# Slice stage of a graph-and-slice-attention kernel: GpSimd's order, full-height bias products, who makes the last tile, and the order of the first steps

### What does this kernel compute?

```python
fx_mid = (x @ W_fx + b_fx).reshape(B, N, H, D).transpose(0, 2, 1, 3)
x_mid = (x @ W_x + b_x).reshape(B, N, H, D).transpose(0, 2, 1, 3)
slice_weights = softmax((x_mid @ W_slice + b_slice) / temp, axis=-1)     # H = 8 heads, G = 64 slices
slice_norm = slice_weights.sum(axis=2)
slice_token = einsum('bhnc,bhng->bhgc', fx_mid, slice_weights) / (slice_norm[..., None] + 1e-05)
q, k, v = slice_token @ W_q, slice_token @ W_k, slice_token @ W_v
attn = softmax(einsum('bhgc,bhkc->bhgk', q, k) * SCALE, axis=-1)
out_slice = einsum('bhgk,bhkc->bhgc', attn, v)
out_x = einsum('bhgc,bhng->bhnc', out_slice, slice_weights)
return out_x.transpose(0, 2, 1, 3).reshape(B, N, INNER) @ W_out + b_out
```

### Which lines change?

GpSimd's loop does the quotient of tile p-2 first, then the remainder of p-3, then the low rows of p+2. The quotient and remainder of the last tile are made by VectorE (`last_weights`), and VectorE takes the sum of the tile before the last ahead of the last tile's maximum. The bias product of the logits, and those of the middle stage, read operands of 128 rows, of which all but 3, 4 or 1 are zero; clearing them is added. A tensor_scalar of 8 columns becomes a tensor_tensor with a constant. At the start of the stage the first three normalisations and first two roundings come before the moments of the last five tiles, the clearing of `f_wp` on VectorE, and the clearing on GpSimd; tile 0 is loaded before the weights, the bias rows after tiles 1 to 3.

```diff
-        bxs = r.take([3, HG], BF16)
-        f_ones3 = r.take([3, TN], BF16)
+        bxs = r.take([P, HG], BF16)
+        f_ones16 = r.take([P, TN], BF16)
+        w_unit = r.take([TN, H])
-        bfx4 = r.take([PAIRS, HG])
+        bfx4 = r.take([P, HG])
-        bo = r.take([1, C])
+        bo = r.take([P, C])
-        nr4 = r.take([PAIRS, P])
+        nr4 = r.take([P, P])
...
@@ block.sync
-            sp.dma_start(wxs, wxs_dram).then_inc(slice_w_in, 16)
-            sp.dma_start(bxs, bxs_dram).then_inc(slice_w_in, 16)
...
-            for j in range(CT):
+            sp.wait_ge(x1_stored[0], 16)
+            load_f(0)
+            sp.dma_start(wxs, wxs_dram).then_inc(slice_w_in, 16)
+            for j in range(1, CT):
                 sp.wait_ge(x1_stored[j], 16)
                 load_f(j)
+            sp.wait_ge(f_ones, 1)
+            sp.dma_start(bxs[0:3], bxs_dram).then_inc(slice_w_in, 16)
             sp.dma_start(wq, W_q).then_inc(qk_in, 16)
             sp.dma_start(wk, W_k).then_inc(qk_in, 16)
+            for j in range(CT):
+                sp.wait_ge(x1_stored[j], 16 * CH)
+            for t in range(R, R + LAG):
+                load_f(t)
...
             for t in range(T):
-                sp.wait_ge(wl_ready, t + 1)
+                sp.wait_ge(wl_ready, min(t + 1, LAST))
+                if t == LAST:
+                    sp.wait_ge(mid_dve, BY_DVE["last_low"])
@@ block.gpsimd
-            pool.memset(f_ones3, 1.0)
+            pool.memset(bxs, 0.0).then_inc(f_ones, 1)
+            pool.memset(f_ones16, 1.0)
             pool.tensor_copy(ident16, ident[:, :])
-            pool.memset(f_first_row[:, 0:G], 1.0)
-            pool.memset(f_first_row[:, G:2 * G], 0.0)
+            pool.memset(w_unit, 1.0 / W_SCALE)
...
-            for cleared in (bfx4, wv_two, g_two, g_blocks, v_blocks, a_blocks):
-                pool.memset(cleared, 0.0).then_inc(mid_clear, 1)
...
             row_lows(0)
             row_lows(1)
-            for p in range(T + 3):
+            for cleared in (bfx4, wv_two, g_two, g_blocks, v_blocks, a_blocks, bo, nr4):
+                pool.memset(cleared, 0.0).then_inc(mid_clear, 1)
+            pool.memset(f_first_row, 0.0).then_inc(mid_clear, 1)
+            pool.wait_ge(mid_clear, 9)
+            pool.memset(f_first_row[0:1, 0:G], 1.0).then_inc(mid_clear, 1)
+            for p in range(T + 2):
+                if 2 <= p < T + 1:
+                    quotient(p - 2)
                 if p >= 3:
                     weight_lows(p - 3)
                 if p + 2 < T:
                     row_lows(p + 2)
-                if 2 <= p < T + 2:
-                    quotient(p - 2)
@@ block.tensor
-                pe.matmul(to, f_ones3, bxs, start=False, stop=True).then_inc(lg_done, 1)
+                pe.matmul(to, f_ones16, bxs, start=False, stop=True).then_inc(lg_done, 1)
@@ block.scalar
-            stds(CT * (CH - 1), T, 2)
-            act.wait_ge(f_ones, 1)
+            act.wait_ge(f_ones, 2)
             row_highs(0)
             row_highs(1)
+            stds(CT * (CH - 1), T, 2)
@@ block.vector
-            dve.memset(f_wp[96:P], 0.0).then_inc(wp_clear, 1)
...
-                c.link(dve.tensor_scalar(f_ss[:, j, :], f_sm[:, j, :], 1.0 / W_SCALE, None, ALU.mult))
+                c.link(dve.tensor_tensor(f_ss[:, j, :], f_sm[:, j, :], w_unit, ALU.mult))
...
-            moments(CT * (CH - 1), T)
+            def last_weights():
+                j = LAST % E_SLOTS
+                dve.wait_ge(rs_ready, T)
+                dve.wait_ge(wl_ready, T - E_SLOTS)
+                dve.tensor_tensor(f_w[:, j, :].rearrange("p (h g) -> p h g", h=H), f_e[:, j, :].rearrange("p (h g) -> p h g", h=H),
+                                  f_rs[:, j, :].unsqueeze(2).to_broadcast([TN, H, G]), ALU.mult).then_inc(mid_dve, 1)
+                dve.wait_ge(wh_ready, T)
+                dve.wait_ge(wT_in[LAST % R], 16 * (LAST // R))
+                dve.tensor_tensor(f_wl[:, LAST % R, :], f_w[:, j, :], f_wh[:, LAST % R, :], ALU.subtract).then_inc(mid_dve, 1)
+
+            dve.wait_ge(f_ones, 2)
             for t in range(X_SLOTS):
                 normed(t)
+            moments(CT * (CH - 1), T)
+            dve.memset(f_wp[96:P], 0.0).then_inc(wp_clear, 1)
             inverses(CT * (CH - 1), T, 2)
             for p in range(T + 1):
+                if p == LAST:
+                    sums(p - 1)
                 if p < T:
                     softmax(p)
-                if p >= 1:
+                if p >= 1 and p != LAST:
                     sums(p - 1)
...
+            last_weights()
```

More of the change, by code:

```diff
@@ L280, in bass_gnn_ffn_kernel @@
         ident16 = r.take([P, P], F16)
-        f_first_row = r.take([1, P])
+        f_first_row = r.take([P, P])
         f_in = r.take([TN, R, C])
@@ L377, in bass_gnn_ffn_kernel @@
                          "vw_low", "aT", "t0", "t1", "t2", "t3")
-        BY_DVE = counted("qkT", "g", "sn", "s0", "nr", "s2", "sT_low", "nr4", "sT_high", "tok_low", "tok_high", "gT_low", "gT_high",
+        BY_DVE = counted("qkT", "g", "last_quotient", "last_low", "sn", "s0", "nr", "s2", "sT_low", "nr4", "sT_high", "tok_low", "tok_high", "gT_low", "gT_high",
                          "vT_low", "vT_high", "a_sub", "a_r", "vw_high", "aT", "t0", "t1", "t2", "t3")
@@ L505, in load_f @@
                 load_rows(f_in[:, t % R, :], x1_dram[t], f_loaded[t % R])
-            for j in range(CT):
+            sp.wait_ge(x1_stored[0], 16)
+            load_f(0)
+            sp.dma_start(wxs, wxs_dram).then_inc(slice_w_in, 16)
+            for j in range(1, CT):
                 sp.wait_ge(x1_stored[j], 16)
                 load_f(j)
+            sp.wait_ge(f_ones, 1)
+            sp.dma_start(bxs[0:3], bxs_dram).then_inc(slice_w_in, 16)
             sp.dma_start(wq, W_q).then_inc(qk_in, 16)
             sp.dma_start(wk, W_k).then_inc(qk_in, 16)
+            for j in range(CT):
+                sp.wait_ge(x1_stored[j], 16 * CH)
+            for t in range(R, R + LAG):
+                load_f(t)
             sp.dma_start(wfx, W_fx.rearrange("(k p) c -> p k c", p=P)).then_inc(mid_w_in, 16)
-            sp.wait_ge(mid_clear, 6)
+            sp.wait_ge(mid_clear, 8)
             for k in range(PAIRS):
@@ L519, in _ @@
             sp.dma_start(wo, W_out.rearrange("(k p) c -> p k c", p=P)).then_inc(mid_w_in, 16)
[L520 to L524, removed]
+            sp.dma_start(bo[0:1], b_out.rearrange("(a c) -> a c", a=1)).then_inc(mid_w_in, 16)
             for t in range(T):
-                sp.wait_ge(wl_ready, t + 1)
+                sp.wait_ge(wl_ready, min(t + 1, LAST))
+                if t == LAST:
+                    sp.wait_ge(mid_dve, BY_DVE["last_low"])
                 sp.dma_start_transpose(w_tr[:, :, t * P:(t + 1) * P], f_wp[:, t % R].rearrange("p h c -> p (h c)")).then_inc(wT_in[t % R], 16)
@@ L1035, in logits @@
                         pe.matmul(to, f_xT[:, t % 2, a, kc, :], wxs[:, b, kc, :], start=(kc + a + b == 0), stop=False)
-                pe.matmul(to, f_ones3, bxs, start=False, stop=True).then_inc(lg_done, 1)
+                pe.matmul(to, f_ones16, bxs, start=False, stop=True).then_inc(lg_done, 1)
             def gather_slices(t):
-                pe.wait_ge(wl_ready, t + 1)
+                pe.wait_ge(wl_ready, min(t + 1, LAST))
+                if t == LAST:
+                    pe.wait_ge(mid_dve, BY_DVE["last_low"])
                 first, last_ = t == 0, t == LAST
@@ L1047, in gather_slices @@
                 last.then_inc(s_done, 1)
-            pe.wait_ge(f_ones, 1)
+            pe.wait_ge(f_ones, 2)
             pe.wait_ge(slice_w_in, 32)
@@ L1073, in _ @@
             pe.wait_ge(mid_w_in, 16 * (PAIRS + 5))
+            pe.wait_ge(mid_clear, 10)
             def turn_s(k, banks):
@@ L1330, in weight_highs @@
             def weight_highs(t):
-                act.wait_ge(fw_ready, t + 1)
+                act.wait_ge(fw_ready, min(t + 1, LAST))
+                if t == LAST:
+                    act.wait_ge(mid_dve, BY_DVE["last_quotient"])
                 if t == 0:
@@ L1368, in _ @@
                                ACT.Copy).then_inc(mid_act, 1)
-            act.wait_ge(mid_clear, 6)
+            act.wait_ge(mid_clear, 8)
             top_blocks("gT", (4, 5), g_blocks)
@@ L1783, in _ @@
                     dve.wait_ge(mid_pe, BY_PE["g"])
-                    dve.wait_ge(mid_clear, 6)
+                    dve.wait_ge(mid_clear, 8)
                     for part in (TOP, BOTTOM):
@@ L1799, in _ @@
             dve.wait_ge(mid_pe, BY_PE["nr_turned"])
-            dve.tensor_copy(nr4, ps[0:PAIRS, 1, 0:P]).then_inc(mid_dve, 1)
+            dve.tensor_copy(nr4[0:PAIRS], ps[0:PAIRS, 1, 0:P]).then_inc(mid_dve, 1)
             dve.wait_ge(mid_pe, BY_PE["sT_high"])
```

### What did one profiled run look like?

How to read it: one execution, slowest core, us unless ns; L and a number is a source line. 1 busy time by engine, 2 the same in 40 slices (tenths; PEclk the granted TensorE clock), 3 DMA queues, 4 the chain that set the end, 5 groups by cost and what they waited for, 6 DMA issues and landing times.

```text
span 664.0 us, 13547 instructions
## 1 busy us (share of the span) xinstructions
PE 610.4 (92%) x3806; PEld 444.9 (67%) x3806; DVE 366.9 (55%) x1029; ACT 277.1 (42%) x627; POOL 158.1 (24%) x223
## 2 busy tenths in 40 slices
PE   3988988999999999999999999999985999988893
PEld 2867967667777777777777666666642566656892
DVE  2749967786576667667422143323355777773331
ACT  2334646776676666666522011110113556542100
POOL 3183200001011011001112011101113787771241
PEclk9979989999999999999999999999996999998997
DMA  6233351201111111111117532123215455652362
GB/s 145 82 75 101 88 66 48 80 7 35 40 48 39 33 46 39 31 46 43 33 50 179 156 94 68 42 75 93 78 51 165 90 107 114 111 80 62 94 202 62
DMA packets 66968, 51.37 MB, mean 77 GB/s; under 512 B 35509, under 2 KB 62992, under 8 KB 66859
## 3 DMA queue, kind: packets, MB, share of 16 engines
q1 hardware_dynamic: 60555, 36.29, 22.3%
q0 software_dynamic: 6368, 14.51, 8.5%
HBM read 27.63 MB, written 16.54 MB: 67 GB/s over the span
## 4 chain that ended last, share of the span: by engine, by line
PE 75%; POOL 9%; issue 5%; DVE 4%; SPq 2%; DMA 2%; ACT 1%; POOLq 0%; DVEq 0%; ACTq 0%
PE ps L886 40%; PE ps L804 6%; PE ps L790 6%; PE ps L796 6%; PE ps L824 5%; PE ps L1143 5%; POOL adj L740 4%; POOL adj L747 3%; POOL adj L732 2%; DMA work<-in_x 2%; PE ps L780 1%; SPq L398 1%; PE ps L1035 1%; PE ps L840 1%; DVE work L1615 0%
## 5 line engine op out<-in xcount | busy, mean ns | idle before, releaser
L886 PE MATMUL ps<-y,adj 125*125 125x512 f16 x1250 | 302.0, 379 | 1.7 <-ACT adj L1204 1.7
L886 PEld LDWEIGHTS ps<-y,adj 125*125 (+1 forms) x1250 | 160.5, 136 | 76.7 <-ACT adj L1204 1.9
L1204 ACT ACTIVATE adj<-ps 128x500 f16<-128x500 f32 (+1 forms) x156 | 117.7, 758 | 58.6 <-PE ps L824 57.8
L1615 DVE SCALAR_TENSOR_TENSOR work<-ps,rcnt,work 125x256 f32<-125x256 f32 x100 | 48.2, 482 | 88.1 <-PE ps L886 64.6
L1446 DVE TENSOR_TENSOR work<-work,low_t 128x512 f16<-128x512 f16 x157 | 66.0, 420 | 23.9 <-PE ps L824 21.9
L1234 ACT ACTIVATE ps<-work 125x256 f32<-125x256 f32 x50 | 20.3, 406 | 124.1 <-DVE work L1615 124.1
L682 POOL DMA_DIRECT2D y_scratch<-work x24 | 12.9, 539 | 247.2 <-DVE work L1414 247.2
L824 PEld LDWEIGHTS ps<-work 128*128 128x128 f16 x628 | 49.4, 98 | 29.7 <-DVE work L1447 0.7
L1447 DVE TENSOR_TENSOR work<-work,key_t 128x500 f16<-128x500 f16 x157 | 64.6, 412 | 0.0
L824 PE MATMUL ps<-work 128*128 128x125 f16 x628 | 62.3, 221 | 0.1
L804 PE MATMUL ps<-wl,work 128*125 128x256 f32 x200 | 55.7, 403 | 4.7 <-DVE y L1414 4.3
(11 more groups left out here) (203 smaller groups left out, 720.5 us busy)
## 6 DMA issues: line engine op xcount, KB each, us to landing
work<-in_x SPq DMA_DIRECT2D x50, 112.0 KB
work<-xr_scratch SPq DMA_DIRECT2D x50, 112.0 KB
adj<-x_scratch SPq DMA_DIRECT2D x50, 112.0 KB
xr_scratch<-work POOLq DMA_DIRECT2D x25, 125.0 KB, 2.3
x_scratch<-work POOLq DMA_DIRECT2D x25, 125.0 KB, 2.2
out<-adj POOLq DMA_DIRECT2D x25, 125.0 KB, 2.2
y_scratch<-work POOLq DMA_DIRECT2D x24, 125.0 KB, 2.2
xr_scratch<-work SPq DMA_DIRECT2D x25, 112.0 KB
```

Of the source, the lines that this page charges most:

```text
L886: last = pe.matmul(ps[0:TN, j % AGG_BANKS[k], :], adj[0:TN, t, bass.ds(TN * n, TN)], y[0:TN, t, :], start=(t == 0), stop=(t == LAST))
L1204: act.activation(adj[:, :, bass.ds(g * SUB * D5, SUB * D5)].rearrange("p s (q d) -> p q s d", q=SUB), ps[:, BANK[q % GC], 0:SUB * KEYS].re ...
L1615: last = dve.scalar_tensor_tensor(out=o, in0=ps[0:TN, j % AGG_BANKS[k], half * C:(half + 1) * C], scalar=rcnt[0:TN, bass.ds(n, 1)], in1=o, ...
```

### How long did it take before?

| | us |
|---|---|
| median of 3 runs | 672.71 |
| lowest, highest run | 665.6, 674.98 |
| profiled execution: its time, its span | 665.85, 664.0 |
| slice stage in the span, first transpose to end of last gather | 503.35 to 603.6 |
| middle stage, then output products | 603.65 to 619.5, then to 651.2 |
| 518 to 587: PE, DVE, ACT, POOL busy | 67.9, 51.9, 39.3, 54.5 of 69 |

### Faster or slower?

The kernel now needs 0.9% more time.

The changed kernel took 671.97 us (median of 12 runs, 668.19 to 676.25), the kernel before 666.99 us (12 runs, 665.01 to 677.54). The ratio is 1.009, 95% interval 1.0059 to 1.0122: 0.9% slower. It is larger than the ratio of the two medians, 1.0075, because it leaves out executions of the kernel before in a second, slower state.

A forecast was written before the change was run, and what follows sets the result against it. It took GpSimd to bound the slice stage at 3.52 us a tile, TensorE nearly as full. Gains of 7 + 1.5 + 3.5 + 0.4, about 12.5 us of 672.7, gave 660 us, range 650 to 668.

The forecast's parts named there:

- steady tiles: Slice stage: a tile goes from 3.52 us to likeliest 3.2, 0.32 us over 22 tiles, 7 us gained.
- fuller bias products: TensorE in the slice stage: with 128 rows loads overlap products, 0.25 us a tile to go.
- start: Start of the slice stage: earlier first normalisation, limited by bias rows landing near 501.7, 1.5 us gained.
- end: Last bias product to last gather: 9.2 us becomes about 5.5 with VectorE's own last tile, 3.5 us gained.
- middle stage: Middle stage after the slice stage: fuller products give 0.4 us.
- The step that failed: GpSimd, slice stage: work between quotient and remainder removes the 0.74 us rounding wait, leaving 2.78 us a tile.
- The 0.35 us for taking turns: Slice stage: VectorE's normalisation and GpSimd take turns, costing GpSimd about 0.35 us a tile.
- The 3.20 us that the forecast gave a tile: Slice stage: likeliest period of a tile in the new order, 3.2 us against 3.52.
- The branch to slower: Slice stage: VectorE's normalisation waits for whole GpSimd operations, tile past 3.9 us, 676 us; any slower result, chance 0.04.
- The 3.15 us that the forecast gave TensorE: Slice stage: TensorE's need per tile once 128-row bias loads overlap the products, about 3.15 us.

### Why was the prediction wrong?

The forecast was 660 us, from 12.5 us of gains (steady tiles, which held the fuller bias products too, start, end, middle stage); the kernel became 0.9% slower, 671.97 us. The forecast counted from 672.7 us, the median of three runs; over twelve runs the kernel before takes 666.99 us. Of its four terms two had the wrong sign, the steady tiles (7 us gained forecast, 8.2 lost) and the start; the other two, together 3.9 us forecast, brought 5.8, of which about 1.3 are the clock.

**The main cause.** In the steady part of the slice stage a tile takes 3.93 us instead of 3.52, 8.2 us over the stage, because the quotient at the head of GpSimd's pass closes a ring of waits after two passes instead of three: remainder, gather, logits, maximum and sum, quotient, remainder, 7.85 us for two tiles. With GpSimd's order alone put back in the changed kernel it took 663.3 us instead of 671.97 and 3.52 us a tile; with the new order alone brought into the old kernel that took 674.83 us, ratio 1.0148, and 4.00 us a tile. With the order kept and TensorE's gather moved behind the logits, which opens the ring to three passes, it took 651.24 us and 3.07 us a tile. A second maximum on VectorE, 0.72 us in every tile, lengthened two tiles together by 0.72 us, not each of them.

**The step that failed** was: one whole tile of work now lies between quotient and remainder, so GpSimd's 0.74 us wait for ScalarE's rounding goes and 2.78 us plus 0.35 us remain. The first half is right, that wait is gone from the profile. The second half, some 3.1 us a tile, looked only at what ends a wait today. An engine's order also says what stands behind a wait: the quotient waits for a sum, and now the remainder of another tile, which TensorE needs for its next logits, stands behind it. The quotient's wait, 1.79 and 0.34 us in turn, 1.07 us a tile, took the place of the 0.74 us. A ring was not looked for. The 0.35 us for taking turns were mis-sized too: without its waits GpSimd spent 2.86 us a tile (3.93 less 1.07), 0.08 over the 2.78. The 3.20 us that the forecast gave a tile is near what the engines can do once the ring is open, 3.07 us.

**The branch to slower** was named, at 676 us, and had the wrong mechanism: VectorE's normalisation was to wait for whole GpSimd operations. In the changed kernel the normalisation took 0.376 us in the steady part and 0.377 before, and VectorE began it straight after the reciprocal. The branch's 3.9 us a tile and 8 us for the stage stand near the measured 3.93 and 8.2, but that is luck: they were worked out from another wait. It was given 0.04 with everything else that could make the kernel slower.

**The bias product with 128 rows.** Forecast 0.25 us a tile. From the first weight load of the logits to the first transpose it was 1.86 us before (550.94 to 552.80) and 1.62 us after (551.23 to 552.85), 0.24 us less. So the mechanism is there: the load of the bias weights now runs under the product before it. The timeline of the kernel before:

```profile
550.94 1.11 PEld L1035 LDWEIGHTS ps<-adj 128*125 128x125 f16 x6
```

The timeline of the changed kernel:

```profile
551.23 1.11 PEld L1041 LDWEIGHTS ps<-adj 128*125 128x125 f16 x6
...
552.42 0.14 PEld L1042 LDWEIGHTS ps<-adj 128*125 128x125 bf16 x1
...
552.85 0.39 PE L1031 MATMUL ps<-adj 125*128 125x125 f16 x4
```

With GpSimd's old order it bought nothing in the steady tiles, 3.52 us with 128 rows and with 3, because TensorE was not what bound them. In the new order the product is a part of the ring: two tiles took 7.99 us with 3 rows and 7.85 with 128. The 3.15 us that the forecast gave TensorE for a tile follow from no row shown there; with the ring open the tiles took 3.07 us, so TensorE needs no more than that.

**The start.** Forecast 1.5 us gained, measured 0.3 us lost at the first logits product (504.94 against 504.61). From the end of the second graph layer to the first row maximum it was 13.37 and 13.36 us in two executions with the old start, and 13.65 to 15.92 us in the five with the new start whose square roots stood ahead of the copy: no gain in any. The 15.92 us hold a VectorE normalisation that took 3.55 us. That the bias rows would land late was foreseen (transpose at 502.32). Overlooked was ScalarE's queue: its copy of the transposes stood behind square roots that waited 2.33 us for moments (the sums behind the last five tiles' variances) that the change had moved back on VectorE. With the roots behind the copy, in one execution, the distance from transpose to logits fell from 2.6 to 1.26 us, and those 13.65 us fell to 12.85.

**The end.** Forecast 3.5 us gained, measured 4.0 (11.96 us from the last maximum to the middle stage before, 7.92 after). About 1.3 us of it is the clock, which the forecast did not count: the last gather took 2.77 us before (600.86 to 603.63) and 1.49 us after (606.48 to 607.97), with a granted clock of 0.74 from 591 to 604 us before and 1.00 from 600 to 608 us after. The chain that was forecast, from the last bias product to the last gather, went from 9.2 to 6.4 us instead of 5.5 (9.2 less 5.5 is 3.7, of which the forecast took 3.5). Of the missing 0.9 us, 0.85 lie in one 8-column operation of VectorE that took 1.02 us beside GpSimd instead of 0.17. So the total is right in part by luck.

**The middle stage.** Forecast 0.4 us gained, measured 1.74. The chain of waits of the kernel before over a pair of its products (line 1095 is the 4-row bias product):

```profile
606.73 0.41 PE ps L1095 x2
607.15 0.64 PE ps L1094 x4
```

The same chain of the changed kernel (line 1104 is that product with 128 rows):

```profile
611.08 0.22 PE ps L1104 x2
611.30 0.45 PE ps L1103 x4
```

Each product of few rows took 0.19 us more than the full one, and the full products that follow it another 0.19 us. There are four such products in this chain (4.29 us before, 2.95 after), and the 1-row bias product later adds 0.4 us in the same way; together they are nearly all of the 1.74 us. The forecast gave its 0.4 us without a working. The Trainium skill (TensorEngine Tiling (Array Packing), Key Properties) says that changing the tiling mode drains TensorE; the rows agree with a cost at either side of the short product. Whether it is that mode which changes here, no run shows.

### What carries over to other kernels?

Before an order is changed on one engine of a pipeline, draw the rings: follow a tile from the moved operation through all queues back to the same engine, add the durations, and divide by the number of passes until it returns. Moving an operation that waits to the head of a pass puts everything in that pass behind its wait and can take a pass from that number; the mark of it in this trace was alternating tile times (3.20 and 4.65 us) and no engine full. A ring that closes in one pass shows no such pairs: with GpSimd's low rows first every tile took 4.35 us. The cure may lie on another engine: here the gather behind the logits turned 3.93 us a tile into 3.07.

### What did the runs show of the hardware?

VectorE's small operations can stretch beside GpSimd's, and a change of their form did not end that. The 8-column operation between sum and reciprocal, 0.17 us when alone, ended with GpSimd's operation both as a tensor_scalar and as a tensor_tensor of two operands in SBUF. The timeline of the kernel before:

```profile
590.20 1.16 POOL L747 TENSOR_TENSOR adj<-adj 125x512 f16<-125x512 f32 x1 [0.74 <-ACT adj L1337]
590.22 1.16 DVE L1764 TENSOR_SCALAR adj<-adj 125x8 f32<-125x8 f32 x1
```

The timeline of the changed kernel:

```profile
602.76 1.16 POOL L748 TENSOR_TENSOR adj<-adj 125x512 f16<-125x512 f32 x1 [0.44 <-ACT adj L1348]
...
602.91 1.02 DVE L1773 TENSOR_TENSOR adj<-adj 125x8 f32<-125x8 f32 x1
```

So the rewrite into a tensor_tensor did not free it. In the changed kernel with TensorE's gather moved behind the logits, a normalisation of 0.41 us took 3.55 us while GpSimd cleared eight tiles (timeline):

```profile
500.10 3.55 DVE L1756 TENSOR_SCALAR adj<-adj,work 125x256 f32<-125x256 f32 x1 [0.49 <-DMA adj<-x_scratch]
...
500.74 2.61 POOL L753 MEMSET adj<- 128x512 f32 x8
```

The Trainium skill (SBUF — State Buffer, "SBUF: two separate sides") has the two engines share a port pair as an exclusive lock, taken by VectorE in a 2-port mode or with two SBUF inputs against a GpSimd operation that reads SBUF. The 1.16 and 1.02 us agree with it: both ended within 0.03 us of GpSimd's operation.

The 3.55 us ended 0.3 us behind the eight clearings, so this operation waited for more than one of GpSimd's. It is not so each time. With the square roots moved behind the copy the same normalisation took 1.35 us and ended at 500.45, while GpSimd cleared from 499.64 to 502.44. In the changed kernel a VectorE tensor_scalar of 5 columns took 0.17 us at 503.17, beside GpSimd's clearing from 502.65 to 505.31. What decides between them no run shows.
